# Both roots of the first slot ahead of its first normalisation, and layer 0's weights loaded and centred one iteration later

**Profiler page.** One profiled execution on the slowest core, in us unless ns is written; L12 is line 12 of the kernel. 1 busy time (PEld: TensorE's weight loads), 2 busy tenths in 40 slices (PEclk: granted clock), 3 DMA queues, 4 the chain that ended last, 5 costly groups with the idle time before them and its releaser, 6 DMA issues.

```text
span 1163.7 us, 31066 instructions; the slowest of 8 cores (1153.4 to 1163.7 us)
## 1 busy us (share of the span) xinstructions
PE 903.9 (78%) x12953; PEld 588.8 (51%) x12953; DVE 578.4 (50%) x1083; ACT 634.5 (55%) x1118; POOL 495.6 (43%) x737
## 2 busy tenths in 40 slices
PE   5339988797879887988899879898793783966847
PEld 2115667676667665766677653332121352545723
DVE  4255556764576555666565542323103567356357
ACT  1246657664665666655666569598890521532230
POOL 3884458843587545676534342223200610420010
PEclk9999589997999999899999889798996555555557
DMA  6277796978796878777877745344412000000000
GB/s 160 61 144 132 172 178 132 164 132 175 162 150 113 162 163 155 164 141 122 149 139 139 140 108 138 93 113 112 118 30 70 1 1 1 1 1 1 1 0 10
DMA packets 216320, 120.67 MB, mean 104 GB/s; under 512 B 183586, under 2 KB 184914, under 8 KB 216180
## 3 DMA queue, kind: packets, MB, share of 16 engines
q1 hardware_dynamic: 216180, 118.68, 50.2%
HBM read 61.60 MB, written 10.89 MB: 62 GB/s over the span
## 4 chain that ended last, share of the span: by engine, by line
PE 42%; ACT 19%; DVE 14%; issue 11%; DMA 7%; POOL 4%; SPq 3%; ACTq 0%; DVEq 0%; POOLq 0%
PE bank L203 17%; ACT dev L739 5%; DVE dev L891 4%; ACT rows L798 3%; DMA rows<-hidden 3%; PE bank L1321 3%; PE bank L629 3%; ACT squares L728 3%; DVE half_inv L873 2%; PE bank L493 2%; PE bank L591 2%; PE bank L616 2%; POOL hidden L1106 1%; DMA scale<-rstd_dram 1%; PE bank L644 1%
## 5 line engine op out<-in xcount | busy, mean ns | idle before, releaser
L1106 POOL TENSOR_TENSOR hidden<-dev,hidden 128x512 f16<-128x512 f32 x160 | 188.8, 1180 | 339.6 <-ACT hidden L745 339.6
L739 ACT ACTIVATE dev<-dev,shift,gain 128x512 f32<-128x512 f32 x160 | 130.8, 817 | 175.8 <-DVE dev L891 175.0
L883 DVE TENSOR_SCALAR dev<-bank,bias 128x512 f32<-128x512 f32 x160 | 119.6, 748 | 196.6 <-PE bank L203 196.0
L891 DVE TENSOR_TENSOR dev<-dev,scale 128x512 f32<-128x512 f32 x160 | 131.0, 819 | 93.2 <-DMA scale<-rstd_dram 92.5
L728 ACT ACTIVATE squares<-dev 128x512 f32<-128x512 f32 x160 | 99.6, 622 | 59.8 <-DVE dev L883 59.5
L203 PE MATMUL bank<-fwd_y,rows 128*128 128x52 f16 x1536 | 104.8, 229 | 15.3 <-DMA rows<-hidden 12.6
L493 PE MATMUL bank<-squares,mean_sel 128*32 128x64 f32 x2560 | 78.1, 246 | 49.3 <-ACT squares L728 46.0
L203 PE MATMUL bank<-hidden,conv_w 128*128 128x512 f16 x384 | 115.4, 412 | 0.0
L203 PE MATMUL bank<-inv_y,half_inv 104*128 104x256 f16 x768 | 114.9, 290 | 0.0
L203 PEld LDWEIGHTS bank<-inv_y,half_inv 104*128 104x128 f16 x768 | 97.7, 147 | 33.1 <-issue 9.1
L203 PEld LDWEIGHTS bank<-fwd_y,rows 128*128 128x128 f16 x1536 | 99.5, 168 | 20.5 <-DMA rows<-hidden 11.1
(11 more groups left out here) (264 smaller groups left out, 1562.4 us busy)
## 6 DMA issues: line engine op xcount, KB each, us to landing
scale<-rstd_dram SPq DMA_DIRECT2D x160, 256.0 KB, 4.1
mix_w<-in_mix_w SPq DMA_DIRECT2D x16, 624.0 KB, 6.3
mix_w<-hidden SPq DMA_DIRECT2D x132, 64.0 KB, 2.0
rstd_dram<-rstd SPq DMA_DIRECT2D x160, 32.0 KB
spec_dram<-stage SPq DMA_DIRECT2D x32, 156.0 KB, 3.3
mixed<-spec_dram SPq DMA_DIRECT2D x16, 312.0 KB, 3.4
variants<-hidden SPq DMA_DIRECT2D x60, 64.0 KB, 2.0
rows<-hidden SPq DMA_TRANSPOSE x128
```

Of the source, the lines that this page charges most:

```text
L739: act.activation(chunk, chunk, ACT.Gelu if 1 <= P < LAYERS else ACT.Identity, bias=shift[:, P:P + 1], scale=gain[:, P:P + 1]).then_inc(s[" ...
L883: dve.tensor_scalar(dev_chunk(g, t), conv_bank(g, t)[:], 1 / W_SCALE, bias[:, P:P + 1], ALU.mult, ALU.add).then_inc(s["dev_ready"], 1)
L891: dve.tensor_tensor(d, d, scale[n % SCALES][:], ALU.mult).then_inc(s["normed"], 1)
L1106: pool.tensor_tensor(state[:, QCOLS + t * CHUNK:QCOLS + (t + 1) * CHUNK], dev_chunk(g, t), state[:, t * CHUNK:(t + 1) * CHUNK], ALU.subtra ...
```

**Timings so far.**

| | us |
|---|---|
| time, median of 3 runs | 1161.81 (1160.83 to 1166.8) |
| the profiled execution's own time | 1165.47 |
| its span, on the slowest core (7) | 1163.7 |
| spans of the eight cores | 1153.4 to 1163.7 |
| PE busy | 903.9 (78%) |
| ACT busy | 634.5 (55%) |
| DVE busy | 578.4 (50%) |
| POOL busy | 495.6 (43%) |

**Computes.**

```
h = layer_norm(x @ fc0_w + fc0_b, ln0_g, ln0_b)
for i in range(4):
    x1 = irfft2(mix(rfft2(h), w1[i], w2[i]))       # 12 x 12 modes kept, 32 channels to 32
    x2 = einsum('bchw,oc->bohw', h, conv_w[i]) + conv_b[i]
    h = layer_norm(x1 + x2, ln_g[i], ln_b[i])       # over the 32 channels
    if i < 3: h = gelu(h)
h = fc3(gelu(fc2(gelu(fc1(h)))))                    # one number for each place: 64 x 64 tokens
h = h + attention(layer_norm(h)) ...                # four token stages follow, on the same core
```

**Change tried.** GpSimd takes the second root of slot 0 at the end of iteration -1, before it has any low part of h to make, where before it came after the first one in iteration 0; VectorE's seed of it moves with it. Piece 0 of layer 0's mixing weights is loaded ahead of the late constants and centred in iteration -1 around the first root; pieces 1 to 3 are loaded in steps 1, 3 and 5 of iteration 0 and centred in iterations 0 and 1 (before: all four were loaded ahead of iteration -1 and centred two in each of the iterations -1 and 0). The fc0 weights are the first transfer and get a semaphore of their own. The loads of x for quads 2 and 3 move from step 0 to step 3.

```diff
-    loads = {"first_in": [(sign[:], "sign"), (raw["fc0_w"], "fc0_w"), (center[:], "center"), (bias_in[:], "bias_in")],
+    loads = {"fc0_in": [(raw["fc0_w"], "fc0_w")],
+             "first_in": [(sign[:], "sign"), (center[:], "center"), (bias_in[:], "bias_in")],
...
+    X_AT, FIRST_WEIGHTS_AT = 3, {(0, 1): 1, (0, 3): 2, (0, 5): 3}
+    FIRST_CENTER_AT = {1: (0, 1, 2), 2: (3, 4, 5), 4: (6,)}
...
+        for t, name in loads["fc0_in"]:
+            sp.dma_start(t, io[name]).then_inc(s["fc0_in"], 16)
         load_x(0)
         for group in ("first_in", "norm_in"):
             for t, name in loads[group]:
                 sp.dma_start(t, io[name]).then_inc(s[group], 16)
+        load_weights(0, 0)
         load_x(1)
         for t, name in loads["late_in"]:
             sp.dma_start(t, io[name]).then_inc(s["late_in"], 16)
-        for piece in range(WEIGHT_PIECES):
-            load_weights(0, piece)
         for g in range(-1, SLOTS):
-            if g + 3 < nq:
-                load_x(g + 3)
...
+                if t == X_AT and g + 3 < nq:
+                    load_x(g + 3)
+                if (g, t) in FIRST_WEIGHTS_AT:
+                    load_weights(0, FIRST_WEIGHTS_AT[g, t])
...
-        dve.wait_ge(s["first_in"], n_loads["first_in"])
+        dve.wait_ge(s["fc0_in"], n_loads["fc0_in"])
...
-                if t % HALF_NCH == 0:
+                if t % HALF_NCH == 0 and (g, t) != (0, 0):
                     root_ops(g, t, range(2))
...
+            if g == -1:
+                root_ops(0, 0, range(2))
...
-                if t % HALF_NCH == 0:
+                if t % HALF_NCH == 0 and (g, t) != (0, 0):
                     of, half = (g, 1) if t == 0 else (g + 1, 0)
                     if 0 <= of < SLOTS:
                         root_rest(of, half)
-                if layer < LAYERS and quad < 2:
-
-                    piece, step = divmod(t, HALF_NCH)
+                piece, step = divmod(t, HALF_NCH)
+                if 0 < layer < LAYERS and quad < 2:
                     for part in CENTER_AT[step]:
                         center_weights(layer, 2 * quad + piece, part)
+                if g == -1 and t in FIRST_CENTER_AT:
+
+                    for part in FIRST_CENTER_AT[t]:
+                        center_weights(0, 0, part)
+                if 0 <= g <= 1 and 2 * g + piece + 1 < WEIGHT_PIECES:
+                    for part in CENTER_AT[step]:
+                        center_weights(0, 2 * g + piece + 1, part)
+            if g == -1:
+                root_rest(0, 1)
```

More of the change, by code:

```diff
@@ L219, in token_tower @@
              "fc1_done fc1_act fc2_done fc2_act fc3_done logit_taken tok_turned tok_ready")
+    names += " fc0_in"
     s = {n: sem(n) for n in names.split()}
```

**Forecast.** The prediction took a chain of single steps to bound the first 80 us, with no engine full. Its terms, 7 + 1 + 4.5 - 2 = 10.5 us saved, gave 1151 us, between 1145 and 1158 us.

**Outcome.** Faster: a run takes 0.81% less time than it did.

The kernel after took 1153.97 us (median of five runs, 1151.44 to 1155.51) against 1161.92 us for the kernel before on the same chip; the ratio is 0.9919 with a 95% interval of 0.9890 to 0.9949, that is 9.4 us less, between 5.9 and 12.8. The profiled execution took 1152.73 us with a span of 1150.9 us on its slowest core, now core 5. The range of the prediction holds it.

A forecast was written before the change was run, and what follows sets the result against it.

The forecast's parts named there:

- The first root, held by the weights' landing and their centring, would start at its seed: GpSimd, slot 0: the root begins at its seed (23.54 us) instead of 30.59, once piece 0 is asked for earlier; 7.05 us.
- 1 for the fc0 weights at the head of the queue: Start of the load queue: fc0 weights lead it with their own semaphore; estimated 1 us more gain.
- The distance from the first to the fifth normalisation would shrink: Slot 0, second link: with the second root ready, spacing falls from 17.65 to 10.3 us at best; 4.5 us taken.
- the lower bound: Second root's store on SyncE: a weight piece issued ahead, landing in 6.3 us, fully blocks it; only 1 us gain left.
- One centring moved into iteration 1 would cost 2 us: GpSimd, iteration 1: a 6.5 us centring moves in where GpSimd was partly idle; 2 us charged.
- Nothing later would absorb the gain: After the first slot: everything starts earlier by the summed 10.5 us, with nothing seen later that would absorb it.
- the premise that no engine is full in the first 80 us: First 80 us: no engine is full; a chain of single steps (root, store, scale load, normalisation) binds the kernel.
- The rival: Stores and scale loads: three late pieces hold them 18.9 us against 12.5 gained, ending near 1168 us; slower given 0.05.
- the granted clock: Whole kernel: the granted clock may shift the time by a few us; no chance given.

**Why the prediction was right, and where its terms were not.**

The kernel got faster by 9.4 us by the ratio (0.9919, interval 0.9890 to 0.9949; 1153.97 us) where 10.5 were forecast (1151 us). The main cause is the chain of the first slot, in two links that each hold about half. (Slot 0 has eight normalisations, which run in iteration 0: the first to fourth need the slot's first root, the fifth to eighth its second, and slot 1 begins with the third root.) GpSimd no longer waits for weights before the first root, and no longer makes the second root after the first normalisation and low part. With the second root put back in the kernel after, 5.1 us of gain are left (ratio 0.9956, interval 0.9924 to 0.9988); so by the ratios its place is worth 4.3 us there and the rest of the change 5.1. The intervals overlap; the profiles bear the split out: with the root put back slots 1, 2, 4 and 19 start 4.1 to 5.0 us later.

- *The first root, held by the weights' landing and their centring, would start at its seed: 7 us, plus 1 for the fc0 weights at the head of the queue.* Right in mechanism: on core 5 the root now starts 0.1 us behind its seed, and the first normalisation is 9.0 us earlier (32.4 against 41.4, medians over the cores). The split was off. With the fc0 load alone put back, the first normalisation comes 2.8 us later, so this term, an estimate without a working, was 2.8 and not 1 (with the load put back VectorE's fold of these weights waits for the bias, the last transfer of its group, and begins at 8.29 us and not at 4.18), and the freed root is the 6.2 that remain. The first piece of the mixing weights was asked for 11.6 us earlier (4.95 against 16.53) and not some 5; GpSimd takes it up at 14.31 with no wait. The 5 would not have done: with the piece at 19.1 and 4.1 us for the parts ahead of the root, the root would have begun near 23.2, 2.5 us behind the seed as it now comes (20.66); that is worked out and was not run. Of the 2.8, 1.2 to 1.8 us are left in slots 1 and 2, and none can be told in the time (0.9921 against 0.9919).
- *The distance from the first to the fifth normalisation would shrink from 17.65 us by 1 to 7.4, likeliest 4.5.* It shrank from 17.0 to 11.6 (medians), 5.4. Putting the second root back in the kernel after restored 16.5. The 4.5 was picked between two bounds, so that it came within 1 us is in part luck: the weight piece issued ahead of the store did not block it for its whole landing time of 6.3 us, as the lower bound had it; with that piece loaded far earlier, the fifth normalisation gained only 0.4 us.
- *What the prediction did not see at this link: it counted on the moved load of x without knowing it.* With the two second-root edits alone in the kernel before, the fifth normalisation gained 2.4 us and the time nothing sure (0.9979, interval 0.9947 to 1.0010). SyncE stood from 39.4 to 47.5 us at the load of x, which waits for a split that now comes after the second root (in the kernel before: from 39.7 to 43.1). With that load moved to step 3 as well, the fifth came 5.9 us earlier. So the move that looks like tidying is a condition of the gain in the kernel before; taking it alone back in the kernel after was not run. Even so slot 1 gained only 2.6 us, since GpSimd still had two centrings in front and one between the low parts; the time fell by 2 us (0.9983).
- *One centring moved into iteration 1 would cost 2 us.* About right at that place: with the centring of pieces 1 to 3 made almost free, slot 1 to slot 2 took 33.9 us instead of 36.1, 2.2 less. Against the kernel before that stretch grew by 1.0 us (35.1 to 36.1). In the time the 2 us are not shown: at slot 19 the kernel with almost free centring was 0.3 us ahead, and the intervals of the times overlap (0.9837 to 0.9931 against 0.9890 to 0.9949).
- *Nothing later would absorb the gain.* This step failed in iteration 0, and with it the premise that no engine is full in the first 80 us: before the change GpSimd was already busy for 14.73 of the 18 us from 42 to 60 and 16.80 of the 20 from 60 to 80. The lead was 14.4 us at the fifth normalisation and 11.7 at slot 1. Two lists are nearly level there. On core 5 GpSimd, full of low parts and centring from 37 us on, ends the third root at 54.3 us; SyncE, slowed at transposing transfers queued behind weight pieces (5.0 us for one issue, against 1.9 at most without them), can store it only at 56.0. Issuing the three late pieces far earlier gave 1.2 us at slot 1, removing the centring's work 0.3, though the third root was done 3.5 us earlier; each uncovered the other. So the sum came near the measured time because two errors went against each other: the gain up to the fifth normalisation was taken 1.9 us too small (12.5 against 14.4), and the 2.7 us lost in iteration 0 were missing. That is luck, not foresight.
- *The rival, that the three late weight pieces hold the chain for 18.9 us and the time ends at 1168 us,* is excluded: with all three out of the way slot 1 came 1.2 us earlier and the time was the same (0.9918 against 0.9919).

Nothing points to the granted clock: over the whole span it is 0.796 to 0.833 on the eight cores before and 0.795 to 0.832 after. It falls to 0.50 (1.2 GHz) in all eight cores from 120 to 130 us before and from 110 to 120 us after, the same dip about 10 us earlier; in the 10 us ahead of it TensorE was busy for 5.6 to 8.1 us before and 6.0 to 7.9 after.

What stays open: between slot 1 and slot 4 the lead over the profile of before shrinks from 11.7 to 8.0 us and is 11.3 again at slot 19. The kernel with the second root moved alone, which hardly differs from before, also falls back against that profile, from 2.0 us ahead at slot 1 to 1.0 behind at slot 4. The eight cores of one profile lie 5.7 us apart at slot 4, both before and after. So I take most of it for the scatter of the one profile of before; that is argued and not shown.

**What to carry to other kernels.**

Where engines work through fixed lists, a moved operation moves all that stands behind it: before moving one, follow what stands behind its new place (here the split of x) to the lists of the other engines that wait for it (here SyncE's load of x, with the scale loads behind it). Price a gain at the point where the chain next passes a full list and not where it is first seen: 5.9 us at the fifth normalisation were 2.6 one slot later. And when two engines are ready within 2 us of each other, an experiment that frees only one of them shows little (0.3 and 1.2 us here); read in the trace who waits for whom in it before calling that engine unimportant.

**What the runs showed of the hardware.**

The issue of a transfer is not of fixed length on SyncE. Where a 624 KB weight piece had been issued ahead of two transposing transfers, the first was issued in 1.2 to 2.3 us and the second in 2.6 to 5.1 us, on all eight cores; with those pieces gone from the stretch none took more than 1.94 us. Four small stores issued right behind such a piece were not stretched (2.59 us together on core 5, against 2.60 without one).

A VectorE operation with two inputs in SBUF was stretched where it met GpSimd. From VectorE's timeline of the kernel after, core 5, then GpSimd's:

```profile
37.49 2.76 DVE L969 TENSOR_TENSOR spec_y<-spec_y,col_sum 128x512 f32<-128x512 f32 x1
```

```profile
38.18 1.53 POOL L1097 TENSOR_TENSOR w_fold<-mix_w 128x624 f32<-128x624 f32 x1
```

Here VectorE's operation began while GpSimd was at work on a low part (37.06 to 38.21 us) and ends 0.54 us after GpSimd's fold does (39.71). In the kernel before, core 7, the same operation began just ahead of one of GpSimd's:

```profile
48.96 0.68 DVE L961 TENSOR_TENSOR spec_y<-spec_y,col_sum 128x512 f32<-128x512 f32 x1
```

```profile
49.01 0.81 POOL L1063 TENSOR_TENSOR newton<-newton,var_eps 128x64 f32<-128x64 f32 x1
```

There it took 0.68 us, and it was GpSimd's small root operation that took 0.81 us, where it takes 0.32 in the first root (30.96 us). The Trainium skill ("SBUF — State Buffer", section "SBUF: two separate sides") calls the port pair of the two engines an exclusive lock, held for a whole instruction, and counts a VectorE operation with two SBUF inputs among those that need it against a GpSimd operation that reads SBUF. The trace agrees: whoever came second was the longer one, 2.76 us against 0.68 on VectorE and 0.81 against 0.32 on GpSimd. So part of the busy time of both engines in iteration 0 is probably waiting; how much was not measured.
